# Values spread by 64-byte transfers, narrower keys and a new order in the attention part

## What was changed

In the last part, the values' matrices are kept in buffers zeroed once; for each group and attention SyncE issues nine transfers from the values (`vt`) to their blocks: 36 rows, four blocks of 16 numbers (64 bytes) each. `values_thrice`, `spread_values` and the matrix `thrice` go. The masked keys are two heads wide (216 instead of 648 for a half), and the scores are nine products a half, with 32 rows each, into three banks. The normalisation goes from VectorE to ScalarE (with two more small GpSimd products per group), the first attention's division by the sum goes from VectorE to GpSimd, the tokens are gathered for one group in a period, the weights have memory of their own and are loaded earlier, and the order of pieces on every engine is new. The core of the diff, without the orders of ScalarE and GpSimd:

```diff
-            old_input = carver(work, 2 * 2 * MAP1 + i * 1536)
-            wqkv.append(old_input(HALF + 1, 2, 3 * D))
-            wproj.append(old_input(PAIR, TRI // 2, D))
+            wqkv.append(tail_tile(HALF + 1, 2, 3 * D))
+            wproj.append(tail_tile(PAIR, TRI // 2, D))
...
+        def spread_values(sp, fr, g):
+            n = nth(*g)
+            sp.wait_ge(fr.sems["vt"], n + 1)
+            if n >= 2:
+                sp.wait_ge(backs[fr.att].sems["o"], n - 1)
+            for i in range(GI):
+                for c in range(GI):
+                    heads = slice(c, GI * TRI, GI)
+                    sp.dma_start(fr.vx[g[1]][T3 * c:T3 * c + T3, i, :].rearrange("p (h d) -> p h d", d=HD)[:, heads, :],
+                                 fr.vt[T3 * i:T3 * i + T3, :].rearrange("p (h d) -> p h d", d=HD)[:, heads, :]
+                                 ).then_inc(fr.sems["v3"], 16)
+        def sp_tail(sp):
+            def period(j, par, live):
+                g = [before(j, par, back) for back in range(DEPTH)]
+                if live(4):
+                    spread_values(sp, fronts[1], g[4])
+                if live(1):
+                    spread_values(sp, fronts[0], g[1])
+                if live(4):
+                    store_group(sp, g[4])
+            periods(sp, NG, DEPTH, period, unrolled=True)
 
...
-            sp.wait_ge(*k2("y", UNITS2))
+            sp.wait_ge(m["w2"], two.m0)
...
+                for vx in fr.vx:
+                    nc.gpsimd.memset(vx, 0.0)
...
             def r(fr, g):
-                c = nth(*g) + 1
-                pool.wait_ge(fr.sems["veps"], c)
+                n = nth(*g)
+                pool.wait_ge(fr.sems["mv"], n + 1)
+                nc.gpsimd.tensor_tensor(fr.nm, fr.mv[:, 0:1], minus_one[0:GT, :], ALU.mult).then_inc(fr.sems["r"], 1)
+                pool.wait_ge(fr.sems["veps"], n + 1)
                 nc.gpsimd.tensor_tensor(fr.r, fr.veps, neg_half[0:GT, 0:1], ALU.pow).then_inc(fr.sems["r"], 1)
-            def kx(fr, g, half):
+                pool.wait_ge(fr.sems["r"], n * 3 + 2)
+                nc.gpsimd.tensor_tensor(fr.nmr, fr.nm, fr.r, ALU.mult).then_inc(fr.sems["r"], 1)
+            def kx(fr, g):
 
                 pool.wait_ge(fr.sems["kT"], nth(*g) + 1)
-                keys = fr.kT[:, half, :].rearrange("p (i t) -> p i t", i=GI).unsqueeze(2)
-                kept = kmask[:, :].unsqueeze(1).unsqueeze(3)
-                nc.gpsimd.tensor_tensor(
-                    fr.kx[:, half, :].rearrange("p (i h t) -> p i h t", i=GI, h=6),
-                    keys.broadcast_to([HALF, GI, 6, T3]), kept.broadcast_to([HALF, GI, 6, T3]), ALU.mult
-                    ).then_inc(fr.sems["kx"], 1)
+                kept = kmask2[:, :].unsqueeze(1).unsqueeze(3)
+                for half in range(2):
+                    keys = fr.kT[:, half, :].rearrange("p (i t) -> p i t", i=GI).unsqueeze(2)
+                    nc.gpsimd.tensor_tensor(
+                        fr.kx[:, half, :].rearrange("p (i h t) -> p i h t", i=GI, h=2),
+                        keys.broadcast_to([HALF, GI, 2, T3]), kept.broadcast_to([HALF, GI, 2, T3]), ALU.mult
+                        ).then_inc(fr.sems["kx"], 1)
 
...
+            def normed(fr, g):
+                n = nth(*g)
+                act.wait_ge(fr.sems["r"], n * 3 + 3)
+                if not (isinstance(n, int) and n == 0):
+                    act.wait_ge(fr.sems["tr"], n)
+                nc.scalar.activation(fr.hn, h_in if fr.att == 0 else fr.h[g[1]], ACT.Identity, scale=fr.r, bias=fr.nmr
+                                     ).then_inc(fr.sems["hn"], 1)
...
             def values(fr, g):
-                act.wait_ge(fr.sems["v"], nth(*g) + 1)
+                n = nth(*g)
+                act.wait_ge(fr.sems["v"], n + 1)
+                if not (isinstance(n, int) and n == 0):
+                    act.wait_ge(fr.sems["v3"], n * (16 * GI * GI))
...
-            def over_sum(g):
-                dve.wait_ge(backs[0].sems["rs"], nth(*g) + 1)
-                nc.vector.tensor_tensor(fronts[0].s[g[1]], backs[0].s2, per_head(backs[0].rs), ALU.mult
-                                        ).then_inc(backs[0].sems["p"], 1)
...
-            def values_thrice(fr, g):
+            def score(fr, g, free):
                 pe.wait_ge(fr.sems["vt"], nth(*g) + 1)
-                third = D * fr.att
-                for i in range(GI):
-                    dst = (psum[0:GT, fr.wide, D * i:D * i + D] if i < 2 else psum[0:GT, third_bank, third:third + D])
-                    last = nc.tensor.matmul(dst, thrice[:, i, :], fr.vt, start=True, stop=True)
-                last.then_inc(fr.sems["v3"], 1)
-            def score(fr, g):
+                if free:
+                    pe.wait_ge(fronts[1 - fr.att].sems["scores"], nth(*free) + 1)
                 for half in range(2):
                     pe.wait_ge(fr.sems["kx"], nth(*g) * 2 + half + 1)
                     for i in range(GI):
-                        last = nc.tensor.matmul(psum[0:GT, fr.narrow, 216 * half:216 * half + 216],
-                                                fr.qx[:, half, GT * i:GT * i + GT], fr.kx[:, half, 216 * i:216 * i + 216],
-                                                start=(i == 0), stop=(i == GI - 1))
+                        for r in range(3):
+                            rows = slice(32 * r, 32 * r + 32)
+                            last = nc.tensor.matmul(psum[0:GT, fr.first + r, 2 * T3 * half:2 * T3 * half + 2 * T3],
+                                                    fr.qx[rows, half, GT * i:GT * i + GT],
+                                                    fr.kx[rows, half, 2 * T3 * i:2 * T3 * i + 2 * T3],
+                                                    start=(i == 0), stop=(i == GI - 1), skip_group_check=True)
                 last.then_inc(fr.sems["s"], 1)
...
             def attend(bk, g):
                 c = nth(*g) + 1
                 pe.wait_ge(bk.sems["pT"], c)
-                pe.wait_ge(fronts[bk.att].sems["vx"], c)
+                pe.wait_ge(fronts[bk.att].sems["v3"], nth(*g) * (16 * GI * GI) + 16 * GI * GI)
...
                 g = [before(j, par, back) for back in range(DEPTH)]
                 if live(1):
                     queries_keys(fronts[0], g[1])
+                if live(3):
+                    attend(backs[0], g[3])
+                if live(1):
                     values(fronts[0], g[1])
+                if live(3):
+                    project_out(backs[0], g[3])
+                if live(4):
+                    score(fronts[1], g[4], before(j, par, 2) if live(2) else None)
+                if live(1):
+                    score(fronts[0], g[1], g[4] if live(4) else None)
                 if live(3):
                     turn_h(fronts[1], g[3])
                 if live(0):
                     project(g[0], range(3))
-                if live(1):
-                    values_thrice(fronts[0], g[1])
                 if live(3):
                     route(g[3])
-                if live(1):
-                    score(fronts[0], g[1])
+                if live(0):
+                    project(g[0], range(3, NTAP))
                 if live(4):
                     turn_p(backs[1], g[4])
-                if live(0):
-                    project(g[0], range(3, NTAP))
+                    attend(backs[1], g[4])
                 if live(3):
                     turn_factors(g[3])
                 if live(4):
-                    attend(backs[1], g[4])
+                    project_out(backs[1], g[4])
                 if live(3):
                     queries_keys(fronts[1], g[3])
-                if live(4):
-                    project_out(backs[1], g[4])
-                if live(3):
                     values(fronts[1], g[3])
-                if live(2):
-                    turn_p(backs[0], g[2])
-                if live(3):
-                    values_thrice(fronts[1], g[3])
-                if live(2):
-                    attend(backs[0], g[2])
                 if live(0):
                     turn_h(fronts[0], g[0])
                 if live(2):
-                    project_out(backs[0], g[2])
-                if live(3):
-                    score(fronts[1], g[3])
+                    turn_p(backs[0], g[2])
```

More of the change, by code:

```diff
@@ L108, in build @@
         scratch = sb("scratch", [P, 1])
+        minus_one = sb("minus_one", [P, 1])
         const_in = sem("const_in")
@@ L268, in build @@
         blocks_set = sem("blocks_set")
-        g_tile = late_tile(P, NTAP, 2 * GT)
+        g_tile = [late_tile(P, NTAP, GT) for _ in range(2)]
+        kmask2 = late_tile(HALF, 2)
         h_in = late_tile(GT, D)
@@ L284, in build @@
             fr.kT = late_tile(HALF, 2, GT)
-            fr.kx = late_tile(HALF, 2, GI * 6 * T3)
+            fr.kx = late_tile(HALF, 2, GI * 2 * T3)
             fr.vt = late_tile(GT, D)
+            fr.nm = late_tile(GT, 1)
+            fr.nmr = late_tile(GT, 1)
             fr.vx = [late_tile(GT, GI, D) for _ in range(2)]
```

(131 more changed lines are left out.)

35 lines of the change are left out of this document (7 added, 28 removed).

## The program it belongs to

```python
h = h + attn(layernorm(h))   # 12 heads of 16; scores at or above the 18th largest of 36 kept, softmax, @ v, projection
h = h + ffn(layernorm(h))    # qkv + top-2 of 8 LoRA experts, plain softmax attention of 12 heads, projection
# per image and head: scores = (q / temp) @ k.T * scale     36 x 36, contraction over 16
#                     out    = softmax(scores) @ v           36 x 16, contraction over 36
```

## Baseline

| what | value |
|---|---|
| time, median of 3 runs | 1216.66 us (1216.23 to 1219.38) |
| the profiled execution: its time, its span | 1221.7 us, 1219.9 us |
| busy over the span: PE, PEld | 1059.3 us (87%), 839.5 us (69%) |
| busy over the span: DVE, ACT, POOL | 801.5 (66%), 568.4 (47%), 481.3 us (39%) |
| chain of work that ended last | PE 40%, DVE 27%, issue 11%, POOL 7%, ACT 6%, SPq 4%, DMA 4% |
| a line of it: the SyncE issue of `wproj`, L420 | 2% |

### Profiler output for the unedited kernel

One profiled execution on the slowest core, in us unless ns is written; L12 is line 12 of the kernel. 1 busy time (PEld: TensorE's weight loads), 2 busy tenths in 40 slices (PEclk: granted clock), 3 DMA queues, 4 the chain that ended last, 5 costly groups with the idle time before them and its releaser, 6 DMA issues.

```text
span 1219.9 us, 24361 instructions
## 1 busy us (share of the span) xinstructions
PE 1059.3 (87%) x8180; PEld 839.5 (69%) x8180; DVE 801.5 (66%) x3795; ACT 568.4 (47%) x1465; POOL 481.3 (39%) x483
## 2 busy tenths in 40 slices
PE   4899999999985999999995548899999999898875
PEld 3467777777664665777774337788888888887864
DVE  2366766666664894344435217899998989898962
ACT  1145444454333887333223444565566556655422
POOL 1133444244423776444343212343434344444432
PEclk9789999999986999999996867899999999999987
DMA  5322222230000000000001100000000000000000
GB/s 141 109 90 72 70 75 71 73 87 16 1 1 1 1 1 1 2 1 1 1 1 32 47 3 1 4 4 3 5 3 5 3 5 3 5 3 7 4 6 6
DMA packets 21327, 29.44 MB, mean 24 GB/s; under 512 B 3647, under 2 KB 20672, under 8 KB 21250
## 3 DMA queue, kind: packets, MB, share of 16 engines
q1 hardware_dynamic: 18818, 26.51, 7.3%
q10 hardware_dynamic: 2432, 1.92, 0.6%
HBM read 26.01 MB, written 1.82 MB: 23 GB/s over the span
## 4 chain that ended last, share of the span: by engine, by line
PE 40%; DVE 27%; issue 11%; POOL 7%; ACT 6%; SPq 4%; DMA 4%; ACTq 1%; DVEq 0%; POOLq 0%
PE psum L1629 9%; DVE work L1040 7%; PE psum L1533 5%; DVE late L1372 4%; PE psum L1529 3%; DMA late<-in_x 3%; PE psum L1807 3%; POOL late L586 3%; DVE late L1360 2%; DVE late L1292 2%; PE psum L1694 2%; PE psum L1708 2%; ACT late L642 2%; SPq L420 2%; PE psum L1559 2%
## 5 line engine op out<-in xcount | busy, mean ns | idle before, releaser
L586 POOL TENSOR_TENSOR late<-late,kmask 96x648 f32<-96x648 f32 x88 | 116.5, 1335 | 157.2 <-ACT late L867 156.9
L1040 DVE SCALAR_TENSOR_TENSOR work<-psum,rstd,work 126x256 f32<-126x256 f32 x256 | 109.0, 479 | 89.3 <-PE psum L1533 89.3
L1533 PE MATMUL psum<-work,late 128*126 128x256 f32 x512 | 133.8, 406 | 0.0
L1629 PE MATMUL psum<-a_wcat,work 64*121 64x257 f32 x576 | 131.8, 380 | 0.2 <-POOL work L466 0.2
L1629 PE MATMUL psum<-swapped,work 64*121 64x257 f32 x576 | 131.8, 380 | 0.0
L1533 PEld LDWEIGHTS psum<-work,late 128*126 128x126 f32 x512 | 95.5, 197 | 35.1 <-issue 22.9
L1629 PEld LDWEIGHTS psum<-a_wcat,work 64*121 64x121 f32 x576 | 101.4, 180 | 11.8 <-issue 1.8
L1629 PEld LDWEIGHTS psum<-swapped,work 64*121 64x121 f32 x576 | 101.4, 180 | 7.7
L718 ACT ACTIVATE work<-work 126x512 f32<-126x512 f32 x64 | 40.6, 634 | 140.4 <-DVE work L1040 140.4
L1807 PE MATMUL psum<-late 96*108 96x216 f32 x528 | 105.1, 348 | 0.0
L485 POOL TENSOR_TENSOR y_mem<-work 126x512 f32<-126x512 f32 x32 | 40.6, 1270 | 152.6 <-DVE work L1073 152.6
(11 more groups left out here) (229 smaller groups left out, 2617.6 us busy)
## 6 DMA issues: line engine op xcount, KB each, us to landing
late<-in_x SPq DMA_DIRECT2D x30, 346.5 KB
late<-in_x SPq DMA_DIRECT2D x30, 220.5 KB
late<-in_x SPq DMA_DIRECT2D x30, 110.2 KB
out<-late SPq DMA_DIRECT2D x22, 81.0 KB
work<-in_wqkv SPq DMA_DIRECT2D x2, 436.5 KB
late<-in_x ACTq DMA_DIRECT2D x2, 346.5 KB
y_mem<-in_a_w SPq DMA_DIRECT2D x1, 480.0 KB
y_mem<-in_pw SPq DMA_DIRECT2D x1, 480.0 KB
```

Source lines behind the costliest of these rows:

```text
L586: nc.gpsimd.tensor_tensor(fr.kx[:, half, :].rearrange("p (i h t) -> p i h t", i=GI, h=6), keys.broadcast_to([HALF, GI, 6, T3]), kept.broad ...
L1040: last = nc.vector.scalar_tensor_tensor(out=z1[p % 2][0:NT1, 2 * c + i, 0:NW], in0=psum[0:NT1, 2 * i + h, at:at + NW], scalar=rstd1[b % 2] ...
L1533: last = nc.tensor.matmul(dst(i, c), x[:, i, NT1 * c:NT1 * c + NT1], wa[:, :], start=False, stop=True, skip_group_check=True)
L1629: last = nc.tensor.matmul(psum[0:T2, 2 * h + i, 0:MEAN], planes[u % 2][rows, h, at:at + T2], weights[rows, kk, 0:MEAN], start=(n == 0), st ...
```

## Timing with the edit

The kernel now needs 4.7% more time.

The changed kernel takes 1275.03 us (median of four runs, 1270.04 to 1278.37), the kernel before 1217.47 us beside it: a ratio of 1.0468 (1.043 to 1.0506), so 4.7% slower. The profiled execution has a span of 1276.5 us.

The account below looks back on a forecast made before the run. VectorE and TensorE, both close to the 20.8 us period, were taken to bound the last part by waiting for each other. 1217 - 95 (shorter period) - 12 (earlier weights) = 1110 us, 8 in 10 between 1065 and 1180.

Parts of the forecast that it names:

- What bounds the kernel: Last part: VectorE 17.4 us and TensorE 18.0 us of a 20.8 us period; neither alone sets it, fixed orders make them wait.
- Work removed: Last part, per period: TensorE falls to 15 us, VectorE below 15 us, ScalarE and GpSimd both stay below 11 us.
- Score products in three strips side by side: TensorE's new scores, 36 products a period: 4 us if three 32-row strips overlap, 14 us one after another; old scores 4.7 us.
- Transfers hidden: SyncE's 18 transfers a period: 0.5 us an issue, 9 us a period, hidden because values are made well ahead of use.
- The way named as the strongest to a slower kernel: Each small transfer costs SyncE or the queue 1.3 us: period 23.4 us, about 1264 us; slower given 0.13.
- Weights loaded earlier: Weights' issues, one holding SyncE 17.4 us ahead of the last part, move behind earlier work; 12 us credited.
- Allowing for waits I take a period of 16.5 us: Last part's period, with TensorE at 15 us: 4.3 us less over 22 groups, 95 us saved.
- The copying products: TensorE's copying of values in the last part: its removal counted as 2.3 us saved a period.

## Afterwards

### Why the prediction was wrong

The changed kernel took 1275.03 us; 1110 us had been predicted, with 1065 to 1180 us as the range and a faster kernel as the likely case. The main cause of the slowdown is TensorE's clock: the changed order leaves it four short waits, 4.2 us of a period of 24.3 us, and its granted clock in the last part falls from 0.97 to 0.77. With ten useless products a period put into those waits and nothing else changed, the clock was 1.00 (850 to 1058 us; 0.79 without them), the period 20.5 us and the kernel 1205.33 us, 70 us faster than without them.

- **What bounds the kernel.** That TensorE and VectorE were both close to the period and neither alone set it, each waiting for the other in fixed orders, was right, but the consequence was not drawn: where in-order engines wait for each other, work taken off them can turn into waiting, as it did here.
- **Work removed.** Right. With the waits filled, TensorE was busy 198.03 us of 208, 19.5 us a period, of which 3.8 us were the added products (0.83 + 2.20 + 0.78 us up to the next product's start): 15.7 us of own work, against the 15 us predicted from 18.0. VectorE came to 15.8 us (160.56 us in 10.1 periods), where below 15 was said, and ScalarE to 11.3 us, where below 11 was said. The amounts taken off were nearly right, but the start was read low: the window of 370 us behind the 18.0 and 17.4 us holds the end of the last part, where the pipeline drains; in 850 to 1058 us TensorE and VectorE were each busy 189 us, 18.9 us a period, so TensorE lost 3.2 us and VectorE 3.1 us, where 3.0 and 3.3 had been added up.
- **Score products in three strips side by side.** Right, and better than the 4 us estimated: two blocks of 1.37 us at full clock. With the wide products put back alone a block took 2.35 us and the kernel 1303.37 us.
- **Transfers hidden.** Right, though each issue took 0.82 us and not 0.5. With the transfers left out altogether the kernel took 1276.01 us, the same. In a period of 16.5 us they and the store would hold SyncE for 15.6 us; no run shows whether they would still be hidden. The way named as the strongest to a slower kernel, a transfer price of 1.3 us, had the time nearly right (1264 us; its own terms add up to 1262) by luck, for its mechanism was wrong.
- **Weights loaded earlier.** Right in kind: the last part began 16.7 us earlier (12 us credited). In the kernel with the useless products it began 13.7 us earlier, and that is most of what it has over the one before (1205.33 against 1220.24 us).
- **The step that failed: "Allowing for waits I take a period of 16.5 us".** Two terms were missing. The waits were 4.2 us, not the 1.5 us above 15 that the sum allowed. By the order and the trace, 3.3 us of them stand there because the second attention's softmax now has to pass from its scores to its output projection inside one turn of TensorE's fixed order, and 0.8 us because the two score blocks follow each other and share a bank. And the price of a product was taken as fixed: at the half clock the same product took 0.36 us instead of 0.19, which is the other 4.2 us (24.7 us, the mean of eight periods, less the 20.5 us of the kernel with useless products). By busy time in 850 to 1058 us a period of the changed kernel is 20.4 us of products and 4.3 us of idle time; 15.7 us of the products is their price at full clock, so 4.7 us is the low clock's. Of the 8.2 us between the 16.5 us predicted and the 24.7 us measured the low clock so makes 4.7, the waits 2.8 (4.3 less the 1.5 allowed) and the work 0.7 (15.7 less 15). The 4.7 and the 4.2 us differ by the half microsecond that the useless products and the idle time left beside them (3.8 and 1.0 us) take over the 4.3 us.
- **The copying products were not pure cost.** With only the transfers put in their place, in the old order, the kernel took 1262.11 us against 1218.83: granted clock 0.86 for 1.00, idle time of TensorE 3.3 us a period for 1.9. That they had stood in waits was not in the sum.

What is shown is that activity in the waits keeps the clock up and gives back 70 us. The thin score products of 32 rows are at most a small part of the loss: with wide ones in their place the clock was 0.84 for 0.79, and with the transfers alone, where the scores are wide too, it fell to 0.86. That the waits, taken away by order alone, would do the same was not: with VectorE's row sums put ahead of the router's choice, the longest wait went from 2.2 to 1.6 us, the clock in 850 to 1058 us from 0.79 to 0.81 and the time to 1245.54 us; with a further order on TensorE and ScalarE the waits were 3.4 us a period, the clock 0.86 and the time 1234.14 us.

### What to carry to other kernels

When an engine with a clock that follows its activity is near its bound, price a change by two sums: the work that is left, and the waits that the removed work had been covering, at either clock level. If TensorE's busy time rises while its work falls, look at the granted clock first; useless products in the waits are a cheap test of whether the clock is the loss. And ahead of handing work to idle transfers, see what stood in the freed slots.

### What was not expected of the hardware

- The granted clock fell to 0.50 with no wait longer than 2.2 us, and in five of eight periods in the second score block or within 0.4 us behind it, when the latest wait was 0.83 us; the kernel before, with waits of 1.1 and 0.7 us a period, kept 1.00 from 850 to 1058 us.
- Idle time of TensorE a period and granted clock in 850 to 1058 us: 1.0 us and 1.00 with the added products, 1.9 and 1.00 before, 3.3 and 0.86 with the transfers alone in the old order, 3.4 and 0.86 with the changed kernel's orders altered on three engines, 3.3 and 0.81 with its row sums ahead of the router's choice, 4.3 and 0.79 in the changed kernel, 4.5 and 0.84 with its scores wide again. More idle time went with a lower clock, but not strictly.
- A transfer of 36 rows with four blocks of 64 bytes held SyncE for 0.82 us (0.97 us with the transfers alone in the old order: 18 in 17.38 us), where a load of 108 whole rows had held it for 0.36 us.
